# A splat and wavelet convolution kernel: order of groups, GELUs, first taps, scales and DMA issues changed

**Profile.** One profiled execution on the slowest core, in us unless ns is written; L12 is line 12 of the kernel. 1 busy time (PEld: TensorE's weight loads), 2 busy tenths in 40 slices (PEclk: granted clock), 3 DMA queues, 4 the chain that ended last, 5 costly groups with the idle time before them and its releaser, 6 DMA issues.

```text
span 244.4 us, 3715 instructions
## 1 busy us (share of the span) xinstructions
PE 200.1 (82%) x1420; PEld 139.2 (57%) x1420; DVE 200.0 (82%) x254; ACT 126.3 (52%) x264; POOL 102.5 (42%) x76
## 2 busy tenths in 40 slices
PE   0101877899999589999999996789999999999970
PEld 0001656768888468688865663455665666665630
DVE  1698979999977985999999999699979999603174
ACT  2524967461679227951199934852197135432330
POOL 1754957950290027000007974609600960196000
PEclk9999999999999979999999999999999999999996
DMA  6990000000002444000000469169612911369656
GB/s 182 382 380 31 0 1 3 0 0 3 12 3 79 125 87 109 0 3 0 3 1 4 119 160 219 40 163 222 149 48 74 130 48 48 148 190 287 155 234 195
DMA packets 11890, 24.65 MB, mean 101 GB/s; under 512 B 5586, under 2 KB 6628, under 8 KB 10724
## 3 DMA queue, kind: packets, MB, share of 16 engines
q1 hardware_dynamic: 10916, 23.67, 34.7%
q10 hardware_dynamic: 960, 0.80, 1.2%
HBM read 6.15 MB, written 4.72 MB: 44 GB/s over the span
## 4 chain that ended last, share of the span: by engine, by line
PE 25%; DVE 22%; ACT 7%; issue 3%; POOL 1%; DMA 1%; DVEq 0%; ACTq 0%; POOLq 0%
PE bank L999 25%; DVE bank L1178 8%; DVE acc L1178 7%; ACT bank L764 3%; ACT kt L789 2%; DVE x_sb L1087 2%; ACT acc L764 1%; DVE x_sb L1241 1%; DMA kt<-kt 1%; DVE kt L1210 1%; POOL xh_t L605 1%; ACT u_hi L774 1%; DVE cv_t L1154 0%; DVE ht L428 0%; DVE r_sb L1230 0%
## 5 line engine op out<-in xcount | busy, mean ns | idle before, releaser
L923 PE MATMUL bank<-kt,xt_u 128*128 128x280 f16 (+14 forms) x648 | 77.4, 279 | 2.7 <-DVE kt L1068 2.7
L923 PEld LDWEIGHTS bank<-kt,xt_u 128*128 128x128 f16 x648 | 60.7, 101 | 16.9 <-POOL kt L575 3.4
L1178 DVE SCALAR_TENSOR_TENSOR bank<-xh_t,dwc,bank 128x1152 f32<-128x1152 f32 x48 | 64.1, 1420 | 1.8 <-ACT bank L764 1.8
L789 ACT ACTIVATE kt<-bank,cbias,small 128x8 f32<-128x8 f32 (+5 forms) x96 | 33.4, 441 | 47.8 <-PE bank L999 47.8
L999 PE MATMUL bank<-xt_u,cv_t 128*128 128x376 f16 (+2 forms) x324 | 52.5, 324 | 4.6 <-ACT kt L789 2.4
L999 PE MATMUL bank<-u_hi,cv_t 128*128 128x376 f16 (+2 forms) x216 | 52.7, 324 | 1.0 <-ACT kt L789 0.9
L999 PEld LDWEIGHTS bank<-xt_u,cv_t 128*128 128x128 f16 x324 | 31.6, 98 | 25.4 <-issue 5.3
L999 PE MATMUL bank<-kt,cv_t 128*128 128x376 f16 (+2 forms) x108 | 35.0, 324 | 0.0
L999 PEld LDWEIGHTS bank<-u_hi,cv_t 128*128 128x128 f16 x216 | 21.1, 98 | 15.4 <-issue 2.0
L621 POOL TENSOR_TENSOR hp<-kt 128x1152 f32<-128x1152 f32 x3 | 7.9, 2623 | 35.3 <-DMA kt<-kt 35.3
L1178 DVE SCALAR_TENSOR_TENSOR acc<-xh_t,dwc,acc 128x1152 f32<-128x1152 f32 x16 | 21.6, 1416 | 0.2 <-ACT acc L764 0.2
(11 more groups left out here) (130 smaller groups left out, 247.4 us busy)
## 6 DMA issues: line engine op xcount, KB each, us to landing
ht<-hp SPq DMA_DIRECT2D x16, 288.0 KB, 5.0
kt<-kt SPq DMA_DIRECT2D x12, 288.0 KB, 2.7
r_sb<-x_sb SPq DMA_DIRECT2D x3, 1152.0 KB, 8.2
out_dram<-r_sb SPq DMA_DIRECT2D x3, 1152.0 KB, 5.0
x_sb<-in_x_dram SPq DMA_DIRECT2D x2, 1152.0 KB, 9.5
x_sb<-in_x_dram SPq DMA_DIRECT2D x1, 2304.0 KB, 15.7
u_hi<-in_L_conv_cv_w_dram SPq DMA_DIRECT2D x1, 576.0 KB, 12.0
x_sb<-x_sb SPq DMA_DIRECT2D x2, 288.0 KB, 5.7
```

What stands on the lines that cost most here:

```text
L789: ins = act.activation(yv[:, h0:h1, c0:c1], ov_[:, h0:h1, c0:c1], ACT.Gelu, bias=cbias[:, 3 * k + m:3 * k + m + 1], scale=cscale)
L923: last = pe.matmul(o[:, lo - r0:hi - r0, c0:c1], xt[:, xs, t % 2, n, :], src[:, lo - ROWS[a][0]:hi - ROWS[a][0], :], start=(first and (xs, ...
L1178: return dve.scalar_tensor_tensor(rows, tap_in(b, t)[:, g0:g1], tap_w(t), rows, ALU.mult, ALU.add)
```

**Timings so far.**

- median of 3 runs: 246.83 us (244.27 to 248.09)
- profiled execution, own time: 246.15 us
- its span: 244.4 us
- mean granted TensorE clock: 0.984
- TensorE busy: 200.1 us (82%)
- VectorE busy: 200.0 us (82%)
- ScalarE busy: 126.3 us (52%)
- GpSimd busy: 102.5 us (42%)

**Computes.**

```python
# x: (4, 32, 96, 96) f32
def reference(x, sigma_x, sigma_y, opacity, dw_w, dw_b, pw_w, pw_b, cv_w, cv_b):
    x = x + splat(_gn(x), sigma_x, sigma_y, opacity)
    x = x + wavelet(_gn(x), dw_w, dw_b, pw_w, pw_b, cv_w, cv_b)
    return x
# _gn: each channel of an image to mean 0, variance 1
# splat: image in four 48 x 48 patches; each of the 2304 pixels of a patch weighs its own
#   translated Gaussian (21 x 21, sigma_x[n], sigma_y[n]); sum over pixels, clipped to 0..1
def wavelet(x, dw_w, dw_b, pw_w, pw_b, cv_w, cv_b):
    ll, ch, cv, cd = _haar_dwt(x)
    t = stack_transposed(ll, ch, cv, cd)             # (4, 128, 48, 48)
    t = _conv2d(t, dw_w, dw_b, groups=128, pad=1)    # 3 x 3 depthwise
    t = _conv2d(t, pw_w, pw_b, pad=0)                # 1 x 1
    t = _conv2d(t, cv_w, cv_b, pad=1)                # 3 x 3, 128 to 128
    t = jax.nn.gelu(t, approximate=False)
    return _haar_idwt(*unstack_transposed(t))
```

**Modification.** The convolution takes the groups of an image in the order 0, 1, 2, 5, 3, 4, and GELUs, waits and the low rows follow it. At a boundary ScalarE evicts the last group of the image before ahead of tap 0 of the next. Tap 0 of image 1 is split: its lower half comes before the split of image 0, and VectorE starts image 1 with the lower half. Tap 0 and u high are done in pairs of groups or halves. VectorE computes `full_scales` behind the moments, and SyncE's queue stores image 0 and fetches the residual of image 2 before the activations of image 2.

```diff
 SPLAT_GROUPS = list(zip(SPLAT_EDGES[:-1], SPLAT_EDGES[1:]))
 HALF = PATCH // 2
 QR = PATCH // 4
-LOW = [(max(r0, HALF), r1) for r0, r1 in GROUPS if r1 > HALF]
+LOW = [GROUPS[g] for g in (5, 3, 4)]
 SUB = HALF * PATCH
 SP = PATCH * PATCH
 PAD = PATCH + 2
...
 
             return range(4 * m, min(4 * m + 4, CH))
 
+        CONV_ORDER = [0, 1, 2, 5, 3, 4]
         TAP_ORDER = [4] + [t for t in range(TAPS) if t != 4]
         W_BANKS = [[0, 1, 2, 3], [4, 5, 6, 7], [8]]
         OFFSET_AT = 3 * P
...
             return (tpad[:, b % 2, 1:PATCH + 1, 1 + HALF * t:1 + HALF * (t + 1)],
                     ht[:, b % 2, SUB * t:SUB * (t + 1)].rearrange("p (h w) -> p h w", w=HALF),
                     *(gn2[:, 12 * (b // PB) + 2 * n + b % PB:12 * (b // PB) + 2 * n + b % PB + 1] for n in (3, 4)))
+
+        def evicted(b, groups):
+
+            return FREE + NC * b + max(CONV_ORDER.index(g) for g in groups) + 1
 
         def edge_rows(g):
 
...
 
                 n = quarter(b)
                 for g in pieces:
-                    sp.wait_ge(gelu_done, FREE + NC * b + (n * (g + 1) - 1) // CR + 1)
+                    sp.wait_ge(gelu_done, evicted(b, range(n * g // CR, (n * (g + 1) - 1) // CR + 1)))
                     if b >= 2 and g == 0:
                         sp.wait_ge(k1_done, b - 1)
                     sp.dma_start(piece(yp[b % 2], b)[g:P:4],
...
             residual_in(0)
             residual_in(1)
             activations_in(1)
+            store(0)
+            residual_in(2)
             low_residual_in()
             activations_in(2)
-            for b in range(B - 2):
-                store(b)
-                residual_in(b + 2)
+            store(1)
+            residual_in(3)
             activations_in(3)
             store(B - 2)
             store(B - 1)
...
                 out_, in_, scale, bias = norm_subbands(b, 1)
                 act.activation(out_, in_, ACT.Identity, scale=scale, bias=bias).then_inc(tpad_right, 1)
 
-            def tap0(b):
+            def tap0(b, pieces):
 
                 act.wait_ge(tpad_left, b + 1)
                 act.wait_ge(tpad_right, b + 1)
                 act.wait_ge(tpad_zero, b % 2 + 1)
-                if b == 1:
-                    act.wait_ge(relu_done, TILES * NG)
-                    act.wait_ge(w_lo_done, len(W_BANKS))
-                    act.wait_ge(cbias_done, 1)
-                for g in range(NC):
+                for g0, g1 in pieces:
                     if b >= 2:
-                        act.wait_ge(u_lo_done, NC * (b - 1) + g + 1)
-                    act.activation(depth(b)[:, g], tap_in(b, 0)[:, g], ACT.Identity, scale=tap_w(0),
-                                   bias=dwc[:, TAPS:TAPS + 1]).then_inc(tap0_done, 1)
+                        act.wait_ge(u_lo_done, NC * (b - 1) + g1)
+                    act.activation(depth(b)[:, g0:g1], tap_in(b, 0)[:, g0:g1], ACT.Identity, scale=tap_w(0),
+                                   bias=dwc[:, TAPS:TAPS + 1]).then_inc(tap0_done, g1 - g0)
+
+            PAIRED = ((0, 2), (2, 4), (4, 6))
+            UPPER, LOWER = (0, NC // 2), (NC // 2, NC)
 
             def depthwise_hi(b):
                 if b == 1:
                     act.wait_ge(splat_done, TILES * NG)
                 if b >= 2:
                     act.wait_ge(cv_done, NC * (b - 1))
-                for g, (r0, r1) in enumerate(GROUPS):
-                    act.wait_ge(dw_done, NC * b + g + 1)
-                    act.activation(u[b % 2][0][:, r0:r1], depth(b)[:, g], ACT.Copy).then_inc(u_hi_done, 1)
-
-            def gelu(b, groups):
-                for g in groups:
+                for g0, g1 in PAIRED:
+                    r0, r1 = GROUPS[g0][0], GROUPS[g1 - 1][1]
+                    act.wait_ge(dw_done, NC * b + g1)
+                    act.activation(u[b % 2][0][:, r0:r1].rearrange("p (g h) w -> p g h w", g=2),
+                                   depth(b)[:, g0:g1], ACT.Copy).then_inc(u_hi_done, g1 - g0)
+
+            def gelu(b, positions):
+                for at in positions:
+                    g = CONV_ORDER[at]
                     r0, r1 = GROUPS[g]
-                    n = NC * b + g
+                    n = NC * b + at
                     act.wait_ge(cv_done, n + 1)
                     if n == 0:
                         act.wait_ge(cbias_done, 1)
-                    if g == 0 and b >= 2:
+                    if at == 0 and b >= 2:
                         act.wait_ge(yp_in[b - 2], 64)
                     yv = y[b % 2].rearrange("p (h w) -> p h w", w=PATCH)[:, r0:r1]
                     ov_ = bank_out[n % 2][:, 0:CR * PATCH].rearrange("p (h w) -> p h w", w=PATCH)
...
             clip_low(2, 0)
             clip_low(2, 1)
             normalise_subbands(0)
-            tap0(0)
+            tap0(0, [UPPER, LOWER])
             normalise_subbands(1)
             for m, taps in enumerate(W_BANKS):
                 act.wait_ge(wtr_done, m + 1)
...
             squares(2, 0)
             clip_low(3, 0)
             clip_low(3, 1)
+            act.wait_ge(w_lo_done, len(W_BANKS))
+            act.wait_ge(cbias_done, 1)
+            tap0(1, [LOWER])
             depthwise_hi(0)
             for g in range(2, NG):
                 clip_low(3, g)
-            tap0(1)
+            act.wait_ge(relu_done, TILES * NG)
+            tap0(1, [UPPER])
             gelu(0, range(1))
             squares(2, 1)
             gelu(0, range(1, 2))
...
             gelu(0, range(2, 5))
             for b in range(1, B - 1):
                 depthwise_hi(b)
-                tap0(b + 1)
                 gelu(b - 1, range(5, NC))
+                tap0(b + 1, PAIRED)
                 gelu(b, range(5))
             depthwise_hi(3)
             gelu(2, range(5, NC))
...
                     if (t, n) == MERGE_WEIGHTS:
                         merge()
 
-            def convolve(q, b2, groups):
-
-                for g in groups:
+            def convolve(q, b2, positions):
+
+                for at in positions:
+                    g = CONV_ORDER[at]
                     r0, r1 = GROUPS[g]
-                    m = NC * b2 + g
+                    m = NC * b2 + at
                     pe.wait_ge(u_lo_done, PB * NC * q + NC * b2 + min(g + 2, NC))
                     pe.wait_ge(gelu_done, FREE + PB * NC * q + m - 1)
                     o = bank_out[m % 2][:, 0:(r1 - r0) * PATCH].rearrange("p (r c) -> p r c", c=PATCH)
...
             pe.wait_ge(low_in, 48)
             pe.wait_ge(u_lo_done, B * NC)
             for (h0, h1), bank in zip(LOW, bank_low):
-                last = [g for g, rows in enumerate(GROUPS) if rows[0] < h1][-1]
-                pe.wait_ge(gelu_done, FREE + NC * (B - 1) + last + 1)
+                pe.wait_ge(gelu_done, evicted(B - 1, [h0 // CR]))
                 pe.matmul(bank[:, 0:(h1 - h0) * PATCH], inverse, y[(B - 1) % 2][:, h0 * PATCH:h1 * PATCH],
                           start=True, stop=True).then_inc(low_inv, 1)
 
...
 
             def depthwise(b, between):
 
-                written = []
-                for n, (g0, g1) in enumerate(HALVES):
-                    dve.wait_ge(tap0_done, NC * b + g1)
-                    written.append(step(add_tap(b, 1, g0, g1)))
+                halves = HALVES[::-1] if b == 1 else HALVES
+                written = {}
+                for n, (g0, g1) in enumerate(halves):
+                    dve.wait_ge(tap0_done, NC * b + NC // 2 * (n + 1))
+                    written[g0] = step(add_tap(b, 1, g0, g1))
                 for t in range(2, TAPS - 1):
-                    for n, (g0, g1) in enumerate(HALVES):
-                        dve.wait_ge(dve_step, written[n])
-                        written[n] = step(add_tap(b, t, g0, g1))
+                    for g0, g1 in halves:
+                        dve.wait_ge(dve_step, written[g0])
+                        written[g0] = step(add_tap(b, t, g0, g1))
                     for work in between.get(t, []):
                         work()
-                for n, (g0, g1) in enumerate(HALVES):
-                    dve.wait_ge(dve_step, written[n])
+                for g0, g1 in HALVES:
+                    dve.wait_ge(dve_step, written[g0])
                     add_tap(b, TAPS - 1, g0, g1).then_inc(dw_done, g1 - g0)
 
             def depthwise_lo(b):
...
             pixels_lo(2, range(2))
             sums(1, 0)
             pixels_lo(2, range(2, TB))
-            full_scales()
             residual(1, 1)
             pixels_lo(3, range(1))
             sums(1, 1)
...
             dve.tensor_copy(rmom, bank_mom).then_inc(mom_read, 1)
             pixels_lo(3, range(1, 3))
             image_moments(0)
+            full_scales()
             full_weights()
             pixels_lo(3, range(3, TB))
             residual(2, 0)
```

**Forecast.** TensorE was taken to bound the convolutions, idling where other engines' program order makes it wait. Gains of 3.5 + 2.9 + 3.0 = 9.4 us off the 246.8 us median, less a 0.6 us hedge, gave 238.0 us, range 235.0 to 242.0.

**Outcome.** Change in run time: -3.2%.

The changed kernel takes 238.13 us (median of 4 runs, 237.87 to 238.7), against 246.84 us before: a ratio of 0.968 with a 95% interval of 0.961 to 0.976. The predicted time was 238.0 us. On a second chip the same pair gave 237.13 against 244.31 us, a ratio of 0.975 (0.971 to 0.979). The medians differ by 8.7 and 7.2 us; the ratios make it 7.8 and 6.1 us.

The account below looks back on a forecast made before the run.

Parts of the forecast that it names:

- The scales: Near 83 us, VectorE's full weight scales moved behind the moments end TensorE's 3.68 us wait for squares: 3.2 to 3.9 us.
- The new wait for the weights: Near 83 us, weights arrive about when TensorE asks for them, so some 0.5 us may come back as waiting.
- The halved first tap: In the front near 83 us, it lets the VectorE chain start a little sooner; no size given.
- The boundary: Between images, the GELU ahead of the first taps removes TensorE waits of 2.4 and about 0.5 us: 2.9 us.
- the wait for the low parts of u ahead of image 1: Between images 0 and 1, TensorE's wait of 2.25 us stays and merely shifts.
- the taps start later: VectorE's taps start at most 0.5 us later, absorbed: under 23 us an image against 26 on TensorE.
- The tail: At the end, earlier last activations let the low results follow the last convolution directly: about 3 us.
- the 10 expected: In SyncE's queue, the last activations leave up to 10 us earlier, with image 0's store and residual ahead.
- The other side: Late first taps of images 2 and 3 and late weights give the gains back: about 249 us; no separate chance.
- hedge: Over the whole kernel, 0.6 us held back from the summed gain for DMA contention and new small waits.

**Why the prediction was right, and where a step of it was off.**

The kernel became about 6 to 9 us faster (8.7 and 7.2 us by the medians of two chips, 7.8 and 6.1 by the ratios), because three places where one engine's program order held up another were reordered: the full weight scales on VectorE, the first taps and the last GELU on ScalarE, and the stores on SyncE's queue. A kernel with only these three moves took 237.82 us, where the whole change took 237.13 to 238.13 us and the kernel before 243.2 to 246.8 us by chip. The new order of groups, the paired taps and the split tap 0 of image 1 added at most 0.7 us beside them in the measured times, which is within their spread.

**The scales (expected 3.2 to 3.9 us).** Image 1 started 3.86 us earlier in the profiled pair. The mechanism was right: the residual of tile 1 starts at 78.93 instead of 82.41, and TensorE's wait for the squares falls from 3.68 to 0.21 us. That the size came out too is luck. The new wait for the weights, put at 0.5 us, was 1.41 us, and what made up for it is a term that the prediction did not have: in the profiled execution of before the granted clock had fallen to 0.50 behind the wait for the squares, and 28 matmuls took 4.74 us that took 3.10 after the change. Three terms make up nearly all of the 3.86 us: 3.47 for the earlier start of the matmuls of the moments (82.94 for 86.41), 1.64 for the fall that went, less 1.41 given back to the weights, 3.70 in sum.

Nor is the pair typical. The scratch DMA ahead of the scales left VectorE idle for 1.60, 1.05 or 0.53 us in three executions of the same code, and the granted clock near 88 us fell in two of them. The move alone, made in the kernel before, is worth 2.0 us by the ratio and 2.5 us by the medians (241.77 against 244.31 us), and about 1.1 us between runs of both whose mean granted clock was at least 0.990. With the scales put back into the changed kernel, the kernel took 238.71 us, 0.9 to 1.5 us more than the two nearest kernels on the same chip. The halved first tap did not let VectorE start sooner: with the scales' move alone, taps single, image 1 started at 148.98, and 0.24 us later in the changed kernel with the same front.

**The boundary (expected 2.9 us).** This is the step that was mis-sized for the profiled pair, and by the clock alone. Both waits for GELUs went, but images 1 to 3 became only 1.79 us shorter on TensorE (81.25 to 79.46). In a second profile of the changed kernel, where the clock did not fall, they took 78.37 us: 2.88 us shorter, as forecast. The prediction said that the wait for the low parts of u ahead of image 1 stays and merely shifts. It grew from 2.25 to 3.09 us. With only the three moves it was still 2.25 us, so the growth comes from the rest of the change: TensorE finished image 0 some 0.6 us earlier than with the scales' move alone, with no wait of 0.4 us for a GELU inside it, and the low parts came 0.24 us later. Behind the wait of 3.09 us the granted clock fell to 0.50, and the six groups of image 1 took 27.60 us instead of the 26.18 that they take where it does not fall. Of these 1.42 us, 0.33 were made up in images 2 and 3 (0.16 us is a wait for VectorE that only the execution without a fall has), so the fall cost 79.46 - 78.37 = 1.09 us. With filler matmuls in that wait the clock stayed at 1.0 and the kernel took 236.39 us, against 237.23 without them.

That the taps start later was said to be absorbed. Nearly: with the three moves alone TensorE waited 0.42 and 0.41 us for the low parts ahead of images 2 and 3. In the changed kernel without a fall 0.16 us of that is left ahead of image 3, and none with one. Images 1 to 3 took 79.20 us with the three moves and 78.37 in the changed kernel, both without a fall. So the rest of the change gains 0.8 us there, and its longer wait of 3.09 us puts that at risk of a fall.

The order itself was given too much of the credit. With the taps ahead of the GELU again, and all else changed, the kernel took 237.22 us, no more than the 237.13 to 238.13 us with the new order on other chips. The paired taps (2.83 us instead of 3.66) and a last group without a border (1.14 instead of 1.88 us) already bring the GELU to 153.95, where TensorE asks for it at 153.5 at the earliest, which leaves a wait of about 0.5 us where there were 2.37. The GELU wait can be removed in two ways and the change does both.

**The tail (expected 3.0 us).** Measured 2.85 us: from the first inverse matmul to the end 10.12 us before, 7.27 after. With the queue's order put back alone, that stretch was 10.05 us and the kernel took 240.25 us. The activations left 16 us earlier, more than the 10 expected; VectorE is done with the result of image 3 by 224.7 and then idles 4.77 us until TensorE delivers the low results, so the surplus gains nothing. The low results still take their 3.44 us, behind the first inverse matmul at 228.63.

**The other side** (weights and taps late, 249 us) did not come. The weights did hold TensorE for 1.41 us, and the late taps held it for 0.42 us an image at most, with the three moves alone.

**The sum.** Expected 3.5 + 2.9 + 3.0 = 9.4 us less 0.6 of hedge. Measured in the profiled pair 3.86 + 1.79 + 2.85 = 8.5 us. The time came out within 0.2 us of the forecast, which is in part luck: the prediction did not name TensorE's clock, and it fell once on each side: the fall that went (1.64 us) made the first term come out, the one that came (1.09 us) took from the second, and the hedge of 0.6 us, meant for DMA contention and small waits, stood in for that. On the second chip the gain was 6.1 to 7.2 us.

Not settled: why the clock falls behind a wait of 3.09 us in one execution and not in the next, and which part of the rest of the change (order of groups, paired or split taps) lengthens that wait. No run tries them apart.

**What to carry to other kernels.**

A wait that an engine's program order causes is priced from the timeline, and moving the blocker is worth that wait only as far as no other chain takes over; undo each part alone, since two parts can remove the same wait. Before a wait of the profile is put into a sum, ask whether it is the same in each execution: a DMA's landing and a fall of the clock are not, and the spread of the runs (3.1 us here, 1.5 with the scales moved) is a sign of it. A term that matches its forecast can still hold two errors, as the scales' did: look for what was given back and what was found. A stage of TensorE that ends sooner ahead of an unchanged chain makes it idle longer in one piece (3.09 us for 2.25 here), and the clock can then take back a part.

**What the runs showed of the hardware.**

Falls of TensorE's granted clock to the 1.2 GHz level did not depend on the length of the wait alone. Over eleven profiled executions, by the wait ahead of image 1:

| wait | executions | clock fell behind it |
|---|---|---|
| 3.08 to 3.09 us | 5 | in 3 |
| 2.90 us | 1 | in 1 |
| 2.24 to 2.25 us | 4 | in 1 |
| filled with matmuls | 1 | in 0 |

The windows behind that wait, of the changed kernel in its first profile and then in its second (length, busy time and matmuls of TensorE, granted clock, DMA share, GB/s):

```profile
149.00:151.00 2.00, 1.83 (x7) 0.50 0.00 0
```

```profile
149.00:151.00 2.00, 1.78 (x12) 1.00 0.00 0
```

Seven matmuls against twelve in the same two microseconds. A fall there cost 1.4 to 1.7 us of TensorE's time. In the second profile of before it cost the kernel nothing, because the next group waited for a GELU in any case: that wait shrank from 2.37 to 0.74 us. Behind the wait for the squares near 83 us the clock fell in both profiles of before (3.68 and 3.11 us of idle time) and did not with the scales put back into the changed kernel (2.58 us). The Trainium skill, "TensorE: Matmul & The Clock Gate", Part 1: The HAM clock gate, says of the slow matmuls with which a kernel starts that their number is "run-variable" for one and the same kernel. The traces here show the like in the middle of a kernel: 27.60 and 26.18 us for the same 162 matmuls behind the same wait of 3.09 us.

The scratch DMA that carries 128 values through DRAM and back kept VectorE waiting for 0.53 to 1.60 us with nothing changed ahead of it. In these three executions that was a spread of 1.1 us, and with the scales behind the moments it is no longer waited for.
